# Last stage of a decoder (quantised feed-forward): quantisation scales for several batches at once, and two elementwise steps on other engines

**Trace summary.** How to read it: one execution, slowest core, us unless ns; L and a number is a source line. 1 busy time by engine, 2 the same in 40 slices (tenths; PEclk the granted TensorE clock), 3 DMA queues, 4 the chain that set the end, 5 groups by cost and what they waited for, 6 DMA issues and landing times. The chain is left out here.

```text
span 1986.9 us, 36662 instructions
## 1 busy us (share of the span) xinstructions
PE 1691.0 (85%) x12393; PEld 1169.1 (59%) x12393; DVE 1487.1 (75%) x3772; ACT 1036.0 (52%) x2728; POOL 839.8 (42%) x1209
## 2 busy tenths in 40 slices
PE   5999878499999857749999999999999999997444
PEld 3666657377777746625566566566566656665222
DVE  4777766655555579848888888888888888874898
ACT  4777751222222223337766666666666666663354
POOL 2444442000000035575665565565565566530234
PEclk9999997599999978969999999999999999999555
DMA  8100000000000000000000000000000000000000
GB/s 213 33 2 2 2 2 1 1 1 1 1 1 1 1 0 1 1 1 1 1 1 1 1 1 1 1 1 1 1 1 1 1 1 1 1 1 1 9 17 19
DMA packets 25898, 16.57 MB, mean 8 GB/s; under 512 B 4489, under 2 KB 25073, under 8 KB 25586
## 3 DMA queue, kind: packets, MB, share of 16 engines
q1 hardware_dynamic: 25714, 14.23, 2.7%
HBM read 12.13 MB, written 2.10 MB: 7 GB/s over the span
## 5 line engine op out<-in xcount | busy, mean ns | idle before, releaser
L1387 ACT ACTIVATE e_prob<-psum,e_neg_max 128x256 f32<-128x256 f32 x512 | 235.5, 472 | 305.4 <-DVE e_neg_max L1291 305.4
L1220 POOL TENSOR_TENSOR e_rs<-e_ssm,minus_half 128x8 f32<-128x8 f32 x192 | 320.6, 1670 | 16.0
L840 ACT ACTIVATE c_gate<-psum 128x512 f32<-128x512 f32 x112 | 66.9, 597 | 226.8 <-PE psum L850 226.8
L1291 DVE TENSOR_REDUCE e_neg_max<-psum 128x2 f32<-128x512 f32 x256 | 164.0, 682 | 27.6 <-PE psum L1473 27.6
L1274 DVE TENSOR_SCALAR e_prob<-e_prob,e_rden 128x256 f32<-128x256 f32 x512 | 167.8, 391 | 4.5
L1218 POOL TENSOR_SCALAR e_ssm<-e_ss 128x8 f32<-128x8 f32 x192 | 47.1, 245 | 292.9 <-DVE e_ss L1280 292.9
L1456 PE MATMUL psum<-ident,e_prob 128*128 128x128 f32 x1024 | 164.2, 283 | 4.9 <-ACT e_probT L1394 3.1
L1499 PEld LDWEIGHTS psum<-ident,e_qk 128*128 128x128 f32 x768 | 94.5, 142 | 123.3 <-issue 114.4
L1440 PE MATMUL psum<-e_probT,e_v 128*64 128x128 f32 x2048 | 161.9, 284 | 2.1 <-ACT e_probT L1394 1.5
L1280 DVE TENSOR_REDUCE e_ss<-e_sq 128x8 f32<-128x512 f32 x192 | 129.6, 676 | 44.4 <-ACT e_sq L1368 36.6
L1440 PEld LDWEIGHTS psum<-e_probT,e_v 128*64 128x64 f32 x2048 | 107.2, 136 | 77.4 <-issue 75.1
(11 more groups left out here) (262 smaller groups left out, 4038.1 us busy)
## 6 DMA issues: line engine op xcount, KB each, us to landing
ctx_tok<-in_ctx SPq DMA_DIRECT2D x4, 512.0 KB, 7.7
out_dram<-f_xo SPq DMA_DIRECT2D x32, 64.0 KB, 1.5
x_tok<-in_x SPq DMA_DIRECT2D x4, 448.0 KB, 6.7
wkv<-in_L_xattn_Wkv SPq DMA_DIRECT2D x1, 1024.0 KB, 5.8
expert_of<-in_c_expert_of SPq DMA_DIRECT2D x1, 704.0 KB, 5.7
wg<-in_L_ffn_w_gate SPq DMA_DIRECT2D x1, 704.0 KB, 6.0
wu<-in_L_ffn_w_up SPq DMA_DIRECT2D x1, 704.0 KB, 7.1
wd<-in_L_ffn_w_down SPq DMA_DIRECT2D x1, 704.0 KB, 6.9
```

The source lines that it names most:

```text
L1220: nc.gpsimd.tensor_tensor(rs[:, c], ssm[:, c], K.half[:, 0:8], ALU.pow).then_inc(rs_s, 1)
L1291: nc.vector.tensor_reduce(neg_max[:, b4, h0:h0 + 3:2], score[odd][:].rearrange("q (h k) -> q h k", h=2), AX, ALU.max, negate=True).then_in ...
L1387: last = nc.scalar.activation(prob[:, b4, h], score[odd][:, 256 * n:256 * n + 256], ACT.Exp, bias=neg_max[:, b4, h:h + 1], accum_out=den[: ...
```

**Old kernel.**

- median of 3 runs: 1990.68 us (1988.62 to 1991.93)
- the profiled execution's own time: 1988.71 us
- its span in the trace: 1986.9 us
- busy in the span: TensorE (PE): 1691.0 us, 85%
- VectorE (DVE): 1487.1 us, 75%
- ScalarE (ACT): 1036.0 us, 52%
- GpSimd (POOL): 839.8 us, 42%
- 1912.18 to 1952.17 us, inside the last stage: DVE busy: 38.06 of 39.99 us
- the same stretch: PE, ACT, POOL busy: 19.95, 21.39, 15.53 us
- the same stretch: granted TensorE clock: 0.50

**Task.**

```python
def _weight_quant(w):
    scale = 1.0 / jnp.clip(jnp.mean(jnp.abs(w)), 1e-05)
    return jnp.clip(jnp.round(w * scale), -1.0, 1.0) / scale

def _act_quant(x):
    scale = 127.0 / jnp.clip(jnp.max(jnp.abs(x), axis=-1, keepdims=True), 1e-05)
    return jnp.clip(jnp.round(x * scale), -128.0, 127.0) / scale

def _bitlinear(x, w):
    return jnp.einsum('bsi,oi->bso', _act_quant(x), _weight_quant(w))

gate = jax.nn.silu(_bitlinear(x, w_gate))
up = _bitlinear(x, w_up)
y = _bitlinear(gate * up, w_down)
x = _layernorm(x + y, axis=-1)
```

**Patch.** The largest absolute value of x is found for four batches in one operation, and clipping, scaling by 1/127 and the reciprocal are done for four columns at once, in a step ahead of their use; those of the product h are done for two batches at once, so h has four buffers. The factor 127 goes into the clipping operation, and the rest of the dequantisation is multiplied in from the weights' means. The scaling of x (xm) moves from VectorE to ScalarE, where it stands first in a step. The rounding of the product (hq) moves from VectorE to GpSimd, where it stands between the power and the normalisation of an older batch. Scaling and rounding of h take batch t-4 in place of t-3, the down projection t-5 and the residual t-6; the pipeline has one step more (LAG 7). The copies of the transposed weights follow after all three are quantised. The store loop is written without steps.

```diff
-    LAG = 6
+    LAG = 7
     C = FB // 128
+    G = 4
...
+        am = sb("am", [S, 2, G])
+        step = sb("step", [S, 2, G])
+        inv = sb("inv", [S, 2, G])
+        dg = sb("dg", [S, 2, 2, G])
+        h = sb("h", [S, 4, FB])
+        am2 = sb("am2", [S, 2, 2])
+        step2 = sb("step2", [S, 2, 2])
+        inv2 = sb("inv2", [S, 2, 2])
+        dh = sb("dh", [S, 4, 2])
...
         @block.gpsimd
         def _(pool):
             def body(t, p):
-                i, b = t - 5, (p - 5) % 2
+                i, b = t - 6, t % 2
                 if live(i, NB):
                     wait(pool, agg, i + 1)
                     nc.gpsimd.tensor_tensor(veps[:, b], mv[:, b, 1:2], K.eps[:, 0:1], ALU.add).then_inc(veps_s, 1)
                     wait(pool, veps_s, i + 1)
                     nc.gpsimd.tensor_tensor(rstd[:, b], veps[:, b], K.half[:, 0:1], ALU.pow).then_inc(rst, 1)
+                i, b = t - 4, t % 2
+                if live(i, NB):
+                    wait(pool, hm_s, i + 1)
+                    wait(pool, hT_p, i - 1)
+                    nc.gpsimd.tensor_tensor(hq[:, b], hm[:, b], K.magic[:].to_broadcast([S, FB]), ALU.subtract
+                                            ).then_inc(hq_s, 1)
+                i, b = t - 6, t % 2
+                if live(i, NB):
                     wait(pool, rst, i + 1)
                     wait(pool, out_s, (i - 1) * 16)
                     nc.gpsimd.tensor_scalar(xo[:, b], r[:, b], mv[:, b, 0:1], rstd[:, b],
...
-            def body(t, p):
-                i, b = t - 6, p
-                if live(i, NB):
-                    wait(sp, x_s, i + 1)
-                    wait(sp, out_s, i * 16)
-                    sp.dma_start(out[i], xo[:, b]).then_inc(out_s, 16)
-            steps(NB, LAG, body)
+            for i in range(NB):
+                wait(sp, x_s, i + 1)
+                wait(sp, out_s, i * 16)
+                sp.dma_start(out[i], xo[:, i % 2]).then_inc(out_s, 16)
...
+            def largest(k):
+                wait(dve, step_s, k - 1)
+                nc.vector.tensor_reduce(am[:, k % 2], K.X[:, G * k:G * k + G, :], AX, ALU.max, apply_absolute_value=True
+                                        ).then_inc(am_s, 1)
+
+            def quantum(k):
+                wait(dve, am_s, k + 1)
+                wait(dve, dg_s, k - 1)
+                nc.vector.tensor_scalar(step[:, k % 2], am[:, k % 2], 1e-5, 1.0 / 127.0, ALU.max, ALU.mult
+                                        ).then_inc(step_s, 1)
+
+            def inverse(k):
+                wait(dve, step_s, k + 1)
+                wait(dve, xm_s, (k - 1) * G)
+                nc.vector.reciprocal(inv[:, k % 2], step[:, k % 2]).then_inc(inv_s, 1)
+
+            def scales(k):
+                wait(dve, step_s, k + 1)
+                wait(dve, g_s, (k - 1) * G)
+                wait(dve, h_s, (k - 1) * G)
+                nc.vector.tensor_tensor(dg[:, k % 2], step[:, k % 2].unsqueeze(1).to_broadcast([S, 2, G]),
+                                        wmean[:, 0:2].unsqueeze(2).to_broadcast([S, 2, G]), ALU.mult).then_inc(dg_s, 1)
 
             nc.vector.tensor_reduce(wsum[:], K.wbraw[:], AX, ALU.add, apply_absolute_value=True).then_inc(wsum_s, 1)
+            largest(0)
+            quantum(0)
+            inverse(0)
             dve.wait_ge(wtot_p, 1)
             then(nc.vector.tensor_scalar(wmean[:], w_b[:, 0:3], 1.0 / (D * FB), 1e-5, ALU.mult, ALU.max))
             then(nc.vector.reciprocal(winv[:], wmean[:]))
-            then(nc.vector.tensor_scalar(dequant[:], wmean[:], 1.0 / 127.0, None, ALU.mult))
+            scales(0)
             for n in range(3):
                 then(nc.vector.tensor_scalar(wq[:, n], K.wbraw[:, n], winv[:, n:n + 1], MAGIC, ALU.mult, ALU.add))
                 then(nc.vector.tensor_scalar(wq[:, n], wq[:, n], -MAGIC, 1.0, ALU.add, ALU.min))
                 nc.vector.tensor_scalar(wqb[:, n], wq[:, n], -1.0, None, ALU.max).then_inc(wr, 1)
+            for n in range(3):
                 dve.wait_ge(wT_p, n + 1)
                 nc.vector.tensor_copy(wT[:, n], hT_b[:, 0:FB]).then_inc(wT_s, 1)
 
             def body(t, p):
-                i5, b5 = t - 5, (p - 5) % 2
-                if live(i5, NB):
-                    wait(dve, y_p, i5 + 1)
-                    wait(dve, x_s, i5 - 1)
-                    nc.vector.scalar_tensor_tensor(out=r[:, b5], in0=y_b[:, 0:D], scalar=dh[:, b5], in1=K.X[:, i5, :],
-                                                   op0=ALU.mult, op1=ALU.add).then_inc(r_s, 1)
-                i, b = t, p
...
-                i3, b3 = t - 3, (p - 3) % 2
+                k = t // G + 1
+                i6, b6 = t - 6, t % 2
+                if live(i6, NB):
+                    wait(dve, y_p, i6 + 1)
+                    wait(dve, x_s, i6 - 1)
+                    nc.vector.scalar_tensor_tensor(out=r[:, b6], in0=y_b[:, 0:D], scalar=dh[:, i6 // 2 % 4, b6:b6 + 1],
+                                                   in1=K.X[:, i6, :], op0=ALU.mult, op1=ALU.add).then_inc(r_s, 1)
+                i3, b3 = t - 3, (t - 3) % 2
+                pair, pb = i3 // 2, i3 // 2 % 2
+                chain = live(i3, NB) and b3
                 if live(i3, NB):
                     wait(dve, h_s, i3 + 1)
-                    nc.vector.tensor_reduce(am2[:, b3], h[:, b3], AX, ALU.max, apply_absolute_value=True
+                    wait(dve, step2_s, pair - 1)
+                    nc.vector.tensor_reduce(am2[:, pb, b3:b3 + 1], h[:, i3 % 4], AX, ALU.max, apply_absolute_value=True
                                             ).then_inc(am2_s, 1)
...
+                if live(i6, NB):
+                    wait(dve, r_s, i6 + 1)
+                    nc.vector.bn_stats(bn[:], r[:, b6]).then_inc(stat, 1)
+                if chain:
                     wait(dve, am2_s, i3 + 1)
...
+                    wait(dve, dh_s, pair - 1)
+                    nc.vector.tensor_scalar(step2[:, pb], am2[:, pb], 1e-5, 1.0 / 127.0, ALU.max, ALU.mult
+                                            ).then_inc(step2_s, 1)
+                if live(i6, NB):
+                    wait(dve, stat, i6 + 1)
+                    wait(dve, x_s, i6 - 1)
+                    nc.vector.bn_aggr(mv[:, b6], bn[:]).then_inc(agg, 1)
+                if chain:
+                    wait(dve, step2_s, pair + 1)
+                    wait(dve, hm_s, (pair - 1) * 2)
+                    nc.vector.reciprocal(inv2[:, pb], step2[:, pb]).then_inc(inv2_s, 1)
+                if live(t, NB):
+                    wait(dve, xm_s, t + 1)
+                    wait(dve, xT_p, t - 1)
+                    nc.vector.tensor_scalar(xq[:, t % 2], xm[:, t % 2], -MAGIC, None, ALU.add).then_inc(xq_s, 1)
+                if chain:
+                    wait(dve, r_s, (pair - 3) * 2)
+                    nc.vector.tensor_scalar(dh[:, pair % 4], step2[:, pb], wmean[:, 2:3], None, ALU.mult).then_inc(dh_s, 1)
+                if live(k, NB // G) and t % G < 2:
+                    (largest, quantum)[t % G](k)
+                i2, b2 = t - 2, t % 2
                 if live(i2, NB):
                     wait(dve, g_s, i2 + 1)
                     wait(dve, gu_p, i2 * 2 + 2)
-                    wait(dve, hm_s, i2 - 1)
-                    nc.vector.scalar_tensor_tensor(out=h[:, b2], in0=u_b[:], scalar=dg[:, b2, 1:2], in1=gate[:, b2],
+                    wait(dve, dg_s, i2 // G + 1)
+                    wait(dve, hm_s, i2 - 3)
+                    nc.vector.scalar_tensor_tensor(out=h[:, i2 % 4], in0=u_b[:],
+                                                   scalar=dg[:, i2 // G % 2, 1, i2 % G:i2 % G + 1], in1=gate[:, b2],
                                                    op0=ALU.mult, op1=ALU.mult).then_inc(h_s, 1)
-                if live(i, NB):
-                    wait(dve, g_s, i - 1)
-                    wait(dve, h_s, i - 1)
-                    nc.vector.tensor_scalar(dg[:, b], dequant[:], amc[:, b], None, ALU.mult).then_inc(dg_s, 1)
-                if live(i3, NB):
-                    wait(dve, hm_s, i3 + 1)
-                    wait(dve, hT_p, i3 - 1)
-                    nc.vector.tensor_scalar(hq[:, b3], hm[:, b3], -MAGIC, None, ALU.add).then_inc(hq_s, 1)
+                if live(k, NB // G) and t % G >= 2:
+                    (inverse, scales)[t % G - 2](k)
             steps(NB, LAG, body)
 
         @block.scalar
         def _(act):
             def body(t, p):
-                i, b = t - 4, p
+                if live(t, NB):
+                    wait(act, inv_s, t // G + 1)
+                    wait(act, xq_s, t - 1)
+                    nc.scalar.activation(xm[:, t % 2], K.X[:, t, :], ACT.Identity, bias=K.magic[:],
+                                         scale=inv[:, t // G % 2, t % G:t % G + 1]).then_inc(xm_s, 1)
+                i, b = t - 5, (t - 5) % 2
                 if live(i, NB):
                     wait(act, hT_p, i + 1)
                     wait(act, y_p, i - 1)
```

(59 more changed lines are left out.)

**After the run.** The kernel now needs 0.66% more time.

The changed kernel takes 2002.04 us (median of 5, 2000.5 to 2007.06) against 1990.68 us before: the ratio of the mean times is 1.0066 with a 95% interval of 1.0047 to 1.0085, so it is slower by about 0.7%. The profiled execution took 2000.5 us and has a span of 1998.7 us, 11.8 us more than before.

A forecast was written before the change was run, and what follows sets the result against it. The prediction took the closed loop from gate to gate through hq, 4.50 us a round, as the bound. Rounds +15.7 us, drain about +3 and start about -2 gave +16.7 us, about 2007.5 us, range 1998 to 2019.

The forecast's parts named there:

- the 3.96 us of one batch: Last stage, before the change: one round from gate start through hm, hq, transposes and projections to the next gate.
- VectorE is relieved but the loop stays: Last stage: VectorE loses most one-column operations, x's scaling and hq, but hq's transposes still precede the next gate's projection.
- The length of the loop's new link: hq on GpSimd: subtraction 1.21 us plus 0.14 us handover, 1.35 us where 0.81 us stood; round 4.50 us.
- the term of +15.7 us: Last stage: 29 rounds that hold the whole loop, each 0.54 us longer.
- The handovers of the new link: Around hq on GpSimd in the loop: some 0.14 us on top of its 1.21 us.
- One more step of drain: End of the last stage: hm, hq and transposes in a row (0.81, 1.21, 0.61), with handovers about +3 us.
- The earlier start: First rounds still without hq, and weight quantisation no longer waiting for each copy: about -2 us, an estimate.
- The way in which it could have been faster: If hq's transposes did not hold up the next gate: GpSimd's work sets about 3.0 us rounds, 1960 us; faster chance 0.09.

**Why the prediction was right, with one link of the loop sized too long.**

- **The cause.** The change is slower because the rounding of the gated product went from a 0.42 us operation on VectorE to a 1.04 us operation on GpSimd, at a place that every round passes through. TensorE's step begins with the transposes of the rounded product of the step just before; the gate's projection, the transpose of x (and its copy on ScalarE) and so the next gate stand behind them, the scaling of the product stands behind the gate on ScalarE, and the rounding behind that. This loop closes once per batch, and the round, from one batch's gate to the next, went from 3.98 to 4.33 us: 28 rounds of 0.36 us more are 10.0 of the 11.8 us by which the span grew. The operation grew by 0.62 us and the round by less, since the rounding now starts 0.08 us after the scaling, where it stood 0.33 us behind VectorE's other work.
- **What set the round before.** VectorE's own work did: it waited 0.2 us in 70 us, and the same loop with a VectorE that is free for the rounding closes in 3.70 us. The prediction took the 3.96 us of one batch as the loop, with the 0.33 us in it, and did not say which of the two was the limit; it wrote of four engines, and the loop passes three at a time (ScalarE, TensorE, and VectorE before or GpSimd after).
- **That it is the rounding and not the rest.** With the rounding alone moved to GpSimd and nothing else changed, the round was 4.33 us and the time 1999.9 us, 0.44% above that of the kernel before, measured beside it (1992.0 us; interval 0.29 to 0.59%). With the whole change but the rounding left on VectorE, the round was 3.70 us and the time 1980.4 us, 0.54% faster than the kernel before (interval 0.38 to 0.71%). So the other parts are a gain, and on top of them the move of the rounding costs about 22 us; from the kernel before it costs 8 to 9 us, as there VectorE already held the round 0.28 us above the 3.70 us of the loop.
- **That it is the loop and not the load.** With everything behind the rounding taken one step later, and GpSimd's rounding as slow as before, the round fell to 2.60 us and the time to 1951.0 us. With another 1.04 us of work given to GpSimd in every round, outside the loop and within the 1.71 us that it sat idle, the round stayed at 4.33 us and the time was 2003.2 us (one run).
- **That VectorE is relieved but the loop stays** was right: VectorE's busy time in a 40 us stretch fell from 38.1 to 23.2 us and that alone bought nothing, since VectorE then waited 1.8 us a round for the gate (25.4 us in 14 rounds). The Trainium skill's page "Perfetto Trace Analysis" (section "Identifying the Most-Contended Engine") says that the engine with the highest occupancy is to be optimised first. VectorE was that engine here by the trace (38.06 of 39.99 us), but relief for it could not pay while the loop was lengthened at the same time; with the rounding kept on VectorE it did pay, by the 0.54% above.
- **The length of the loop's new link was mis-sized.** The prediction took 1.21 us for the rounding on GpSimd, from a multiplication of the same size with a broadcast operand in an earlier stage. It measured 1.04 us, so the round grew by 0.36 us and not by 0.54 us, and the term of +15.7 us measured +10.6 us, the last round included. The handovers of the new link were put at 0.14 us and measured 0.08 and 0.06 us.
- **The ends.** One more step of drain was put at +3 us and measured +3.4 us. The earlier start was put at -2 us and measured -3.9 us: -1.8 us in the preparation of the weights and -2.1 us in the first two rounds, which in the changed kernel no rounding holds up yet.
- **The sum.** Forecast were 2007.5 us in a range of 1998 to 2019; measured were 2002.0 us. The two terms that were off, 5 us in the rounds and 2 us at the start, err in the same direction; 1.7 us by which this execution reached the last stage later go the other way in the traces. With 1.04 us in place of 1.21 us the forecast would have been about 2002.4 us (estimate: 29 rounds of 0.37 us, +3, -2); that this lies so near the measured time is partly luck, as the 1.9 us too little at the start and those 1.7 us cancel.
- **The way in which it could have been faster** (the transposes of the rounded product not holding up the gate, a round of about 3.0 us, 1960 us) is what the kernel with one step more shows: 2.60 us and 1951.0 us. The mechanism was right for a condition that the changed kernel does not meet, and its price 9 us too high: GpSimd's four operations add up to 2.59 us.

**What to carry to other kernels.**

When an engine is nearly full, look in the timeline for a closed path from one batch's operation to the same operation of the next batch before moving work off that engine: if the work lies on such a path, its duration and handovers on the new engine count in full in the length of that path, whatever the old engine gains, and the longer of the path and the fullest engine's own work was the round here (3.98 us by VectorE's work before, 4.33 us by the path after). The cure is a matter of order: one more step between producer and consumer (2.60 in place of 4.33 us a round here) lets a slow engine be slow. To tell a loop from a load, add the same work, no more than the engine's idle time, once outside the suspected loop, and see whether the round moves.

**What the runs showed of the hardware.**

- GpSimd's subtraction of 128x512 with a broadcast column took 1.04 us, 2.5 times VectorE's 0.42 us for the same rounding, which VectorE did with a constant in place of the column. The Trainium skill's page "GPSIMD Engine Reference" (section "Engine selection") puts two-input elementwise work on GpSimd at about 2 times VectorE's time; the trace has a somewhat larger ratio.
- A VectorE operation can stand still for as long as a GpSimd operation runs. In the kernel with only the rounding moved, the 128x3 tensor_scalar that makes the dequantisation factors (dg) started 0.11 us after GpSimd's operation and ended with it, at 1913.88 against 1913.86 us; it took 0.95 us there and 0.23 us in the kernel before. With the added GpSimd operation the same happened to the rounding of x (0.85 us in the middle, 0.27 us without it), while reductions and the operations that read PSUM kept their times (0.68 and 0.34 us). The Trainium skill's page "SBUF — State Buffer" (section "Who interferes with whom") says that tensor_scalar can use the port pair which VectorE shares with GpSimd, and that whichever comes second then waits for the whole operation of the other, while tensor_reduce never contends; these rows agree. They do so for GpSimd's subtraction of two tensors only: in the changed kernel the rounding of x, a tensor_scalar, took 0.23 to 0.35 us while GpSimd's normalisation (0.80 us) was running, and 0.22 to 0.23 us outside it, so there it did not wait for the whole operation. The standstill cost no time here, as the waiting operations were not on the loop: the round was 4.33 us with it and without it.
